# A decoder layer on one core: attention segments in another order, preparation at new places

**Profile.** How to read it: one execution, slowest core, us unless ns; L and a number is a source line. 1 busy time by engine, 2 the same in 40 slices (tenths; PEclk the granted TensorE clock), 3 DMA queues, 4 the chain that set the end, 5 groups by cost and what they waited for, 6 DMA issues and landing times. The chain is left out here.

```text
span 979.7 us, 12586 instructions
## 1 busy us (share of the span) xinstructions
PE 726.7 (74%) x4360; PEld 413.5 (42%) x4361; DVE 611.7 (62%) x1484; ACT 399.0 (41%) x784; POOL 193.3 (20%) x161
## 2 busy tenths in 40 slices
PE   0749697888979688868988788898852678777840
PEld 0424344433323333334554343223332677777830
DVE  6357366577767559745866678687433557577542
ACT  0204354445534544343444355475530433344220
POOL 7413000200203102410312001000324111122025
PEclk9859799989888988998898899999865688988875
DMA  9570805235040711071051531500051333454257
GB/s 270 166 132 32 164 1 98 64 51 97 25 90 1 167 28 44 22 164 31 34 99 34 90 80 20 98 1 1 34 182 70 104 130 128 128 174 147 91 176 247
DMA packets 73816, 91.07 MB, mean 93 GB/s; under 512 B 6880, under 2 KB 64608, under 8 KB 73760
## 3 DMA queue, kind: packets, MB, share of 16 engines
q1 hardware_dynamic: 72224, 86.15, 35.7%
q0 software_dynamic: 1536, 4.20, 1.3%
HBM read 62.80 MB, written 27.26 MB: 92 GB/s over the span
## 5 line engine op out<-in xcount | busy, mean ns | idle before, releaser
L596 ACT ACTIVATE prob<-ps 128x512 f32<-128x512 f32 (+3 forms) x512 | 250.3, 518 | 283.1 <-PE ps L740 142.3
L993 DVE TENSOR_REDUCE mx<-ps 128x1 f32<-128x512 f32 (+3 forms) x512 | 280.0, 582 | 133.7 <-PE ps L722 67.8
L738 PE MATMUL ps<-qst,kst 98*128 98x512 bf16 (+3 forms) x512 | 185.4, 370 | 49.4 <-issue 36.9
L719 PE MATMUL ps<-kst,qst 96*128 96x512 bf16 (+3 forms) x512 | 182.1, 371 | 42.6 <-DMA qst<-spill 18.6
L738 PEld LDWEIGHTS ps<-qst,kst 98*128 98x128 bf16 x512 | 51.2, 101 | 195.9 <-issue 97.8
L754 PE MATMUL ps<-prob,v 128*32 128x512 f32 (+3 forms) x1024 | 128.3, 576 | 5.3 <-ACT pv_sb L653 4.2
L719 PEld LDWEIGHTS ps<-kst,qst 96*128 96x128 bf16 x512 | 53.2, 104 | 84.7 <-DVE mx L993 30.8
L871 PE MATMUL ps<-w_hi,h_hi 128*128 128x256 f32 x160 | 54.6, 341 | 37.8 <-DVE h_lo L1160 37.8
L551 POOL TENSOR_TENSOR parts<-rem,parts 128x512 bf16<-128x512 f32 x32 | 36.9, 1158 | 216.0 <-ACT parts L616 216.0
L344 POOL TENSOR_TENSOR w_lo<-w_raw,w_hi 128x1024 fp32r<-128x1024 f32 x18 | 42.6, 2367 | 156.9 <-ACT w_hi L621 156.9
L669 ACT ACTIVATE h_all<-ps 128x256 f32<-128x256 f32 (+1 forms) x64 | 27.3, 437 | 103.9 <-PE ps L871 103.9
(11 more groups left out here) (127 smaller groups left out, 1135.2 us busy)
## 6 DMA issues: line engine op xcount, KB each, us to landing
spill<-parts SPq DMA_DIRECT2D x32, 384.0 KB, 2.9
w_raw<-in_wi SPq DMA_DIRECT2D x10, 1024.0 KB, 5.3
w_raw<-in_wo_e SPq DMA_DIRECT2D x10, 1024.0 KB, 5.9
qst<-spill SPq DMA_DIRECT2D x16, 384.0 KB, 6.1
qst<-spill SPq DMA_DIRECT2D x48, 128.0 KB, 6.9
kst<-spill SPq DMA_DIRECT2D x16, 384.0 KB, 7.2
kst<-spill SPq DMA_DIRECT2D x48, 128.0 KB, 8.1
dsp<-disp SPq DMA_DIRECT2D x11, 512.0 KB, 5.6
```

What stands on the lines that cost most here:

```text
L596: act.activation(prob[:, kt, h, q0:S], e_bank[n % N_E][:, q0:S], ACT.Exp, scale=SCALE).then_inc(e_done, 1)
L719: mm = pe.matmul(dst[:, o:o + w], qst[p][0:SROWS, h, qt * P:(qt + 1) * P], kst[p][0:SROWS, h, 0:w], start=True, stop=True)
L738: mm = pe.matmul(dst[:, q0:S], kst[p][0:XROWS, h, kt * P:(kt + 1) * P], qst[p][0:XROWS, h, q0:S], start=True, stop=True)
L993: i = dve.tensor_reduce(mx[:, JOBS.index(j) % 2, hh, qt:qt + 1], s_bank[k % N_S][:, o:o + w], AX_X, ALU.max)
```

**Timings so far.**

| what | value |
|---|---|
| time, median of 3 | 984.66 us (975.26 to 994.44) |
| profiled execution, its own time | 981.46 us |
| its span | 979.7 us |
| TensorE busy | 726.7 us (74%) |
| VectorE busy | 611.7 us (62%) |
| ScalarE busy | 399.0 us (41%) |
| GpSimd busy | 193.3 us (20%) |
| mean granted TensorE clock | 0.859 |

**Computes.**

```python
x = x + _L0_attn_ref(_layernorm(x), Wq, Wk, Wv, Wo, bo)             # causal, rope
x = x + _L0_xattn_ref(_layernorm(x), ctx_768, Wq, bq, Wkv, bkv, Wo, bo)
x = x + _L0_ffn_ref(_layernorm(x), gate_weight, ln_gamma, ln_beta, wi, wo, ...)
# attention:  softmax(q @ k.T * scale) @ v, per head; then @ Wo + bo
# ffn:        top-1 of 8 experts, 512 places each; wo(gelu(wi(x))) * weight + residual
```

**Patch.** Self 2 comes before cross 0, and cross 0 before self 3. Stacks and values alternate by a segment's place in the order (`PAR`), and no longer by sequence. All preparation of a segment now stands in the segment before it, jobs 0 to 3, and all that follows a segment in jobs 2 and 3 of the next one. A fourth `xb` holds the residual of every sequence, so that sequence 3 is loaded at the start. The values of a head lie 17 columns apart, where they lay 32 apart; a product still reads 32 columns and uses 17. The buffers of `xn` alternate in the order of use, with a wait for the reader of two uses ago.

```diff
-SEGMENTS = [(a, 2 * pair + p) for pair in range(B // 2) for a in range(2) for p in range(2)]
+SEGMENTS = [(0, 0), (0, 1), (0, 2), (1, 0), (0, 3), (1, 1), (1, 2), (1, 3)]
+PAR = {seg: n % 2 for n, seg in enumerate(SEGMENTS)}
+TURN = {seg: n // 2 for n, seg in enumerate(SEGMENTS)}
+VS, VW = HD + 1, H * (HD + 1) + HD
...
-    put(0, 6, ("lnx", 1))
-    put(0, 13, ("xT", 1), 2)
-    put(1, 6, ("qk", 1), 2)
-    put(2, 6, ("rT", 1), 2)
-    put(3, 6, ("v", 1), 2)
-    for s, (a, b) in enumerate(SEGMENTS):
+    for s in range(len(SEGMENTS) + 1):
         at = G * s
-        if a == 0:
-            put(at + 5, 12, ("kc", b), 2)
-            put(at + 6, 3, ("oT", b, 0), 1)
-            put(at + 6, 6, ("o", b, 0))
-            put(at + 6, 8, ("lny", b))
-            put(at + 7, 0, ("yT", b), 2)
-            put(at + 7, 6, ("qc", b), 2)
-            put(at + 7, 13, ("vc", b), 2)
-        else:
-            if b + 2 < B:
-                put(at + 4, 7, ("lnx", b + 2))
-                put(at + 4, 14, ("xT", b + 2), 2)
-                put(at + 5, 4, ("qk", b + 2), 2)
-                put(at + 5, 12, ("rT", b + 2), 2)
-                put(at + 6, 8, ("v", b + 2), 2)
-            put(at + 6, 11, ("oT", b, 1), 2)
-            put(at + 7, 0, ("o", b, 1), 5)
-            put(at + 7, 7, ("fin", b))
-            put(at + 8, 6, ("tT", b), 2)
-            put(at + 8, 10, ("logit", b))
-            put(at + 8, 13, ("rank", b))
+        if s + 1 < len(SEGMENTS):
+            a, b = SEGMENTS[s + 1]
+            if a == 0:
+                put(at, 4, ("lnx", b))
+                put(at, 11, ("xT", b), 2)
+                put(at, 16, ("qk", b), 3)
+                put(at + 2, 1, ("rT", b), 3)
+                put(at + 3, 2, ("v", b), 3)
+            else:
+                put(at, 2, ("lny", b))
+                put(at, 10, ("yT", b), 2)
+                put(at + 2, 1, ("qc", b), 3)
+                put(at + 2, 11, ("kc", b), 3)
+                put(at + 3, 5, ("vc", b), 3)
+        if s > 0:
+            a, b = SEGMENTS[s - 1]
+            put(at + 2, 4, ("oT", b, a), 2)
+            put(at + 2, 9, ("o", b, a), 3)
+            if a == 1:
+                put(at + 2, 14, ("fin", b))
+                put(at + 3, 8, ("tT", b), 2)
+                put(at + 3, 12, ("logit", b))
+                put(at + 3, 15, ("rank", b))
...
-            V = [sba(f"v{p}", [P, T, H, 2 * HD]) for p in range(2)]
-            xb = [sba(f"xb{n}", [P, T, D]) for n in range(3)]
+            V = [sba(f"v{p}", [P, T, VW]) for p in range(2)]
+            xb = [sba(f"xb{n}", [P, T, D]) for n in range(B)]
...
-                    if b + 3 < B:
-                        load_rows(b + 3)
...
                 sp.dma_start(disp[n * CAP:(n + 1) * CAP, :].rearrange("(t p) d -> p t d", p=P),
                              tok[:, :, :]).then_inc(d_zero, 16)
+            load_rows(3)
...
             def norm_part(f, n):
 
-                b = f[1]
+                b, k = f[1], cnt.norm[f]
+                if n == 4 and k >= 2:
+                    kind, before = cnt.norms[k - 2]
+                    if kind == "fin":
+                        dve.wait_ge(d_res[before], 16)
+                    else:
+                        for c in range(C):
+                            full(dve, ("xT" if kind == "lnx" else "yT", before, c))
...
-                mm = pe.matmul(pv_bank[32 * hh:32 * hh + 32, q0:S], V[b % 2][:, kt, GH * g + hh, :], prob[:, kt, hh, q0:S],
+                mm = pe.matmul(pv_bank[32 * hh:32 * hh + 32, q0:S], V[PAR[a, b]][:, kt, VS * (GH * g + hh):VS * (GH * g + hh) + 2 * HD], prob[:, kt, hh, q0:S],
```

More of the change, by code:

```diff
@@ L148, in __init__ @@
         self.ring, self.score, self.exp, self.split, self.norm, self.bias = {}, {}, {}, {}, {}, {}
+        self.norms = []
         for w in walk():
@@ L154, in __init__ @@
                         self.norm[f] = len(self.norm)
+                        self.norms.append(f)
                         if f[0] != "fin":
@@ L274, in build, with v_rows @@
         x_lo = sb("x_lo", [P, 2, C, CAP], F32R)
+        def v_rows(p, t0, t1):
+            return V[p][:, t0:t1, 0:H * VS].rearrange("p t (h d) -> p t h d", d=VS)
         yg, rg = (k[:, :, :].rearrange("p h s -> p (h s)").bitcast(F32).rearrange("p (n d) -> p n d", n=B * T) for k in kst)
@@ L291, in build @@
         d_wqkv = sem("d_wqkv")
-        d_x = [sem(f"d_x{n}") for n in range(3)]
+        d_x = [sem(f"d_x{n}") for n in range(B)]
         c_ready, v_ready, z_ready = sem("c_ready"), sem("v_ready"), sem("z_ready")
@@ L308, in build @@
         pv_full, pv_moved = sem("pv_full"), sem("pv_moved")
-        res_ready, d_res = sem("res_ready"), two("d_res")
+        res_ready, d_res = sem("res_ready"), [sem(f"d_res{b}") for b in range(B)]
         tokg_ready, tok_ready = sem("tokg_ready"), sem("tok_ready")
@@ L375, in stack_full @@
         def stack_full(a, b):
-            return ((b // 2) * 2 + a + 1) * 16 * (1 + len(Q_PLACES))
+            return (TURN[a, b] + 1) * 16 * (1 + len(Q_PLACES))
         def max_rows_sent(j):
             a, b, g = j
-            return ((b // 2) * 2 + a) * 32 + 32
+            return TURN[a, b] * 32 + 32
         @block.sync
@@ L387, in stack_places @@
             def stack_places(f):
-                p = f[1] % 2
+                p = PAR[0 if f[0] == "rT" else 1, f[1]]
                 if f[0] == "rT":
@@ L427, in max_job @@
                 for part in range(2):
-                    sp.dma_start(qst[b % 2][SROWS + part:SROWS + part + 1, GH * g:GH * g + GH, :].rearrange("p h (t c) -> p (h t) c", c=P),
-                                 mrow[16 * part:16 * part + 16, k % 2, :]).then_inc(d_max[b % 2][g], 16)
+                    sp.dma_start(qst[PAR[a, b]][SROWS + part:SROWS + part + 1, GH * g:GH * g + GH, :].rearrange("p h (t c) -> p (h t) c", c=P),
+                                 mrow[16 * part:16 * part + 16, k % 2, :]).then_inc(d_max[PAR[a, b]][g], 16)
             def load_rows(b):
-                sp.dma_start(xb[b % 3][:, :, :], x[b].rearrange("(t p) d -> p t d", p=P)).then_inc(d_x[b % 3], 16)
+                sp.dma_start(xb[b][:, :, :], x[b].rearrange("(t p) d -> p t d", p=P)).then_inc(d_x[b], 16)
             def load_ctx(b):
@@ L450, in fill @@
                     sp.wait_ge(res_ready, b + 1)
-                    sp.dma_start(resid[b].rearrange("(t p) d -> p t d", p=P), xn[b % 2][:, :, :]).then_inc(d_res[b % 2], 16)
-                    if b + 3 < B:
-                        load_rows(b + 3)
+                    sp.dma_start(resid[b].rearrange("(t p) d -> p t d", p=P), xn[cnt.norm[f] % 2][:, :, :]).then_inc(d_res[b], 16)
             load_rows(0)
@@ L521, in _ @@
             pool.memset(tok[:, :, :], 0.0).then_inc(z_ready, 1)
-            for v in V:
-                pool.memset(v[:, :, :, HD:2 * HD], 1.0).then_inc(v_ready, 1)
-            pool.wait_ge(v_ready, 2)
+            for p in range(2):
+                pool.memset(v_rows(p, 0, T)[:, :, :, HD:VS], 1.0).then_inc(v_ready, 1)
+                pool.memset(V[p][:, :, H * VS:VW], 1.0).then_inc(v_ready, 1)
+            pool.wait_ge(v_ready, 4)
             pool.memset(kst[0][SROWS:XROWS, :, :], 1.0).then_inc(v_ready, 1)
-            pool.wait_ge(v_ready, 3)
+            pool.wait_ge(v_ready, 5)
             pool.memset(kst[1][SROWS:XROWS, :, :], 1.0).then_inc(v_ready, 1)
-            pool.wait_ge(v_ready, 4)
+            pool.wait_ge(v_ready, 6)
             def add_bias(a, b):
@@ L535, in add_bias @@
                 for t in range(T):
-                    ins = pool.tensor_tensor(xb[b % 3][:, t, :], xb[b % 3][:, t, :], bo_sb[a], ALU.add)
+                    ins = pool.tensor_tensor(xb[b][:, t, :], xb[b][:, t, :], bo_sb[a], ALU.add)
                 ins.then_inc(bias_ready, 1)
@@ L560, in fill @@
                         pool.tensor_tensor(tok[:, t, :], tok[:, t, :], bet_sb, ALU.add).then_inc(tok_ready, 1)
-                    pool.tensor_tensor(xn[b % 2][:, :, :], xn[b % 2][:, :, :], xb[b % 3][:, :, :], ALU.add).then_inc(res_ready, 1)
+                    k = cnt.norm[f] % 2
+                    pool.tensor_tensor(xn[k][:, :, :], xn[k][:, :, :], xb[b][:, :, :], ALU.add).then_inc(res_ready, 1)
                 if kind == "rank":
@@ L635, in fill @@
                     name = f + (n,)
-                    move(name, V[b % 2][:, 2 * n:2 * n + 2, :, 0:HD], src=bank(name).rearrange("p (t h d) -> p t h d", t=2, h=H))
+                    move(name, v_rows(PAR[0, b], 2 * n, 2 * n + 2)[:, :, :, 0:HD], src=bank(name).rearrange("p (t h d) -> p t h d", t=2, h=H))
                 if kind in SPLIT_KINDS:
@@ L710, in score @@
                 a, b, g = j
-                p = b % 2
+                p = PAR[a, b]
                 hh, tiles = S_USES[a][n]
@@ L729, in score_T @@
                 kt, hh = divmod(m, GH)
-                h, p = GH * g + hh, b % 2
+                h, p = GH * g + hh, PAR[a, b]
                 n = cnt.exp[j, m]
                 if m == 0:
-                    pe.wait_ge(v_ready, 4)
```

(26 more changed lines are left out.)

**Estimate beforehand.** The prediction took TensorE, with its fixed order of work, as the bound, so only its waits could go: 984.7 - 35 + 13 = 963 us, 8 times in 10 between 943 and 984.

**Effect.** Faster: a run takes 0.83% less time than it did.

The changed kernel takes 973.4 us (median of 20 runs, 969.02 to 978.96) against 983.08 us (20 runs) for the kernel before on the same chips: a ratio of 0.9917, with a 95% interval of 0.989 to 0.9944. That is 8 us by the ratio and 10 us by the medians. The profiled execution took 969.57 us.

The account below looks back on a forecast made before the run.

Parts of the forecast that it names:

- 35 us of TensorE's waits: TensorE's waits hanging on where preparation stands: 18.6 us at cross starts + about 16 us at L738 should go.
- 13 us come back: Costs set against the gain: about 10 us of new waits in the third job, about 3 us that VectorE gives back.
- 18.6 us at the cross starts: Four waits at L719 for a stack back from HBM; `qc` now ends in the third job, so all should go.
- about 16 of the 41.8 us at the transposed scores: Waits at L738, 36.9 and 4.9 us: most of two about 10 us waits in self stretches go, of the rest little.
- late maxima rows: L738's waits read as maxima rows issued behind `rT`'s stack copies on the same queue; 9.5 us in the sampled self stretch.
- the rows would now pass ahead of most stack copies: `rT` ends in the third job, so maxima rows precede most stack copies; `kc` still ends just ahead of the next rows.
- about 10 us for crowding on two PSUM banks in the third job: Third job now holds split, `oT`, `o` and maxima together on two PSUM banks: about 10 us of new waits, estimated.
- about 3 us for VectorE: Time that VectorE gives back, about 3 us, set against the 35 us gain.
- The case that was named for a slower kernel: Crowded third job costs TensorE about 7 us in each of seven segments: 49 against 35 us, near 999 us; over 2% slower 0.06.
- The order of segments and the stride of the values change no matmul's size: Said of the attention part's TensorE work; the sum holds no term for order or stride.

**Why the prediction was wrong in size.**

**The outcome and its main cause.** The prediction was 963 us, a gain of 22; measured were 973.4 us against 983.1, ratio 0.9917 (0.989 to 0.9944), a gain of 8 to 10 us. The forecast took 35 us of TensorE's waits away and let 13 us come back. In the two profiled executions 31 us left and 18 us came back: all waits of TensorE went from 215.6 to 202.7 us, its busy time stayed (726.7 and 727.0 us), and the span became 12 us shorter. The largest part of what came back, and the main cause of the small gain, are waits for VectorE's row maxima, which rose from 13.9 to 33.2 us.

**What left.** The forecast was 18.6 us at the cross starts, where TensorE waited for a query stack to come back from HBM, and about 16 of the 41.8 us at the transposed scores, which wait for the maxima rows that SyncE sends. Measured: 18.6 and 12.4. The reading of these waits as late maxima rows was right: with the rows sent from GpSimd's queue, so that no stack copy stands before them, the waits at the transposed scores fell from 29.4 to 9.7 us and the time from 973 to 951 us. That the rows would now pass ahead of most stack copies held only in part: the longest such wait was still 8.6 us, where it had been 10.2.

**The failed term: what comes back.** The sum set about 10 us for crowding on two PSUM banks in the third job and about 3 us for VectorE. Waits for maxima alone rose by 19.3 us. For its 3 us the prediction gave no row; of VectorE it had only a busy time, 74.6 of 100 us, which leaves room on the mean. The trace after shows what the mean hides. In a segment's first job a norm has a part in each slot. In one such job, between two reductions of 0.69 us VectorE ran a copy and seven short steps, and TensorE waited three times, 3.7 us in all, within 6 us. Of the 33.2 us, 19 stand beside a norm in a first job and 10 beside the last norm of a sequence. Not all of the rise is due to the new places: with old order and old places, and the new buffers and stride alone, these waits were already 20.6 us. The third job's crowding was nearer its estimate: 8.5 us more at the turned maxima, where TensorE turns a job's row maxima and needs a bank that VectorE still reads, about 2.1 us in each of six segments. The case that was named for a slower kernel, 7 us lost there in every segment, did not come. On the other side 6.5 us of waits for the negated maxima went, which the sum did not have.

**What the order does.** "The order of segments and the stride of the values change no matmul's size" is true, and the sum put the order at nothing. Yet the new order with all preparation at its old places took 0.989 of the time before (0.9864 to 0.9915), as little as the whole change, and the old order with the new buffers and stride 0.996 (0.9921 to 0.9998). So the new places, on which the whole forecast rested, earned nothing beside the order that the times of all executions show. Set against the order alone they moved TensorE's waits: they took away 24 us (9.9 us at the cross starts, 14.2 us for late maxima rows) and added 20 us (11.7 us for VectorE's maxima, 8.8 us at the turned maxima).

How the order alone becomes faster is open. With old places it took half of the waits at the cross starts (18.6 to 9.9 us), but all waits together only from 215.6 to 212.8, and its profiled execution was as long as that of the kernel before (981.7 and 981.5 us). Its four shorter executions had a mean granted clock of 0.863 to 0.868, where the kernel before on the same chip had 0.851 to 0.860. With the maxima rows on GpSimd's queue in both, order and buffers were worth 17 us (962.2 to 945.5 us). The two profiled executions of that pair lie 11 us apart, and TensorE's waits 10 us (195.4 to 185.1, with 7 us of it at the cross starts); the shorter executions of the new order again had a higher clock, 0.874 to 0.881 against 0.864 to 0.871. Whether the order brings the higher clock was not tested. Nor is it settled whether the new places earn something at a like clock: the three executions of the changed kernel at 0.858 took 969.6 to 978.1 us, the one of the order alone 981.7. The new places were not run in the old order: there the norm before a cross segment would stand ahead of the output of the self segment that it needs, so the new order is also what makes the new places possible.

**Is VectorE's amount of work the cause?** In part. With the row maxima taken over half of each row, the kernel before took 965.7 us and the changed one 951.6: a distance of 14 us in place of 10 by the medians, of 18 in place of 8 by the ratios. With their spread of about 5 us each, these runs do not say whether the amount of work holds back a small part of the missing gain or most of it. Two thirds of the waits for maxima stayed (22.5 of 33.2 us). And with late rows out of the changed kernel the waits for maxima stayed at 33.4 us, so they were not the other side of those waits.

**Is crowding the cause?** It is where the new waits stand, but making room did not bring the time back. With the norm parts two slots apart and the splits one slot earlier, the wait for maxima fell from 33.2 to 24.8 us and that at the turned maxima from 12.9 to 2.1, yet the kernel took 1024 us: the shift put stack copies ahead of the maxima rows, and the waits at the transposed scores rose from 29.4 to 77.4 us. With the rows on GpSimd's queue the same places took 961 us against 951 for the crowded ones, with other waits in their place. No set of places in these runs beat the old ones (945.5 us with the new order and the rows on GpSimd's queue); which of the new waits costs how much is still open.

**What the change left in place.** The largest gain that any run found was in the queue. Rows of 4 KB, ready at 184.2 us, were sent at 188.8, behind a stack copy in SyncE's program that waited for its own data, and TensorE waited 4.7 us for them. Sending the maxima rows from GpSimd's queue was worth 23 us to the kernel before and 22 us to the changed one. The Trainium skill, page "DMA: Bandwidth & Descriptors", section "Issuing engines are not separate DMA queues", says that starting transfers from several engines saves only the sequencer's time to start them, which is usually small beside the transfer. This case's runs differ: what was saved was the wait of a ready transfer behind one that was not ready, and that was worth 22 us to the changed kernel.

**To carry to other kernels.**

Work that a kernel puts at fixed slots is priced slot by slot: look at what an engine has to do between two of the steps that another engine waits for, not at its busy share. Before preparation is moved, follow the small, urgent transfers through the program of the queue that issues them, and give them a queue of their own first. When a change has several parts, measure each alone: here the order, which seemed neutral, took the kernel to the same time without the new places. And set the mean granted clock of the executions beside their times before a difference is put down to the waits of one trace.

**What the runs showed of the hardware that was not expected.**

Halving the columns of the maxima made the kernel before 19 us faster (984.9 to 965.7 us), while TensorE's listed waits hardly moved (215.6 to 213.5 us in total). Most of the difference stands in TensorE's busy time: 726.7 us before and 715.1 with halved maxima, for the same 4360 matmuls, where the spans of the two profiled executions are 14.5 us apart. One stretch shows a part of it, the kernel before first:

```profile
60.00:130.00 70.00, 55.57 (x365) 29.10 (x364) 44.97 (x128) 24.83 (x56) 12.45 (x12) 0.80 0.43 83
60.00:130.00 70.00, 55.75 (x413) 30.54 (x412) 36.22 (x135) 28.50 (x66) 12.46 (x12) 0.90 0.37 80
```

With the same busy time TensorE did 365 matmuls in the one and 413 in the other, at a mean granted clock of 0.80 and 0.90 (the last column but two). So the list of waits is not a full account of a kernel's time. All four executions with halved maxima had a mean clock of 0.864 to 0.872 over the whole span, the seven of the kernel before on the same chip 0.851 to 0.860. Whether the shorter work of VectorE brought the higher clock, no run tells.
